# Streaming the norm before attention, moving the bias table's products, and a deeper expert pipeline

**Trace summary.** One profiled execution on the slowest core, in us unless ns is written; L12 is line 12 of the kernel. 1 busy time (PEld: TensorE's weight loads), 2 busy tenths in 40 slices (PEclk: granted clock), 3 DMA queues, 4 the chain that ended last, 5 costly groups with the idle time before them and its releaser, 6 DMA issues. The chain is left out here.

```text
span 1021.0 us, 24161 instructions
## 1 busy us (share of the span) xinstructions
PE 759.2 (74%) x7837; PEld 470.3 (46%) x7837; DVE 725.1 (71%) x1814; ACT 642.0 (63%) x1446; POOL 579.9 (57%) x743
## 2 busy tenths in 40 slices
PE   2867888888888888888888689945376522999960
PEld 2444444445445444544444334420065421888850
DVE  2586888888888888888888742679766760777757
ACT  2557888888888878888888522148433321888850
POOL 0036778777677677677687669010005674566660
PEclk8897999999999999999999889977655555999995
DMA  9009999999000000000000032030001112233317
GB/s 224 1 2 179 139 188 139 52 5 3 0 0 0 0 0 0 0 0 0 0 0 0 1 95 74 0 103 1 0 1 38 48 53 58 71 88 88 88 54 246
DMA packets 107900, 51.97 MB, mean 51 GB/s; under 512 B 42560, under 2 KB 100696, under 8 KB 107856
## 3 DMA queue, kind: packets, MB, share of 16 engines
q1 hardware_dynamic: 101472, 41.24, 30.7%
q0 software_dynamic: 4544, 9.38, 2.8%
q10 hardware_dynamic: 1840, 0.79, 0.4%
HBM read 19.40 MB, written 29.44 MB: 48 GB/s over the span
## 5 line engine op out<-in xcount | busy, mean ns | idle before, releaser
L534 DVE SCALAR_TENSOR_TENSOR l_m<-l_m,l_eta,lp_g 128x256 f32<-128x256 f32 x512 | 219.3, 475 | 36.5 <-PE lp_g L646 26.0
L383 POOL TENSOR_TENSOR s_w<-l_kw,l_m 128x512 f32<-128x512 f32 x192 | 238.3, 1280 | 10.4 <-DVE l_m L534 10.4
L480 ACT ACTIVATE l_kw<-s_w,l_keep_lr 128x256 f32<-128x256 f32 x384 | 171.3, 507 | 0.0
L1344 POOL DMA_INDIRECT f_yg<-f_yr,f_xmeta x78 | 81.9, 1050 | 54.9 <-DVE f_yr L1638 42.7
L1339 POOL DMA_INDIRECT f_xg<-f_xrow,f_place x64 | 62.5, 976 | 54.7 <-DVE f_place L1569 36.1
L1629 DVE TENSOR_TENSOR f_hs_lo<-f_hh,f_hs_hi 128x512 bf16<-128x512 f32 x78 | 50.4, 688 | 36.4 <-ACT f_hs_hi L1325 36.4
L473 ACT COPY l_wt<-lp_b 128x512 f32<-128x512 f32 x96 | 56.4, 588 | 27.8 <-PE lp_b L639 27.8
L1319 ACT ACTIVATE f_hh<-fp_v,f_bcol 128x256 f32<-128x256 f32 x156 | 61.1, 475 | 19.6 <-PE fp_v L1438 17.9
L388 POOL TENSOR_TENSOR l_kw<-s_w,l_keep 128x512 f32<-128x512 f32 x64 | 65.2, 1040 | 0.0
L639 PE MATMUL lp_b<-s_cst,s_w 128*128 128x128 f32 x384 | 62.2, 285 | 2.2 <-ACT s_w L521 1.3
L1453 PE MATMUL fp_y<-s_w_both,f_hs_hi 128*128 x312 | 55.9, 273 | 5.2 <-DVE f_hs_lo L1629 3.7
(11 more groups left out here) (311 smaller groups left out, 1946.7 us busy)
## 6 DMA issues: line engine op xcount, KB each, us to landing
f_xg<-s_pad SPq DMA_DIRECT2D x1, 17280.0 KB, 123.2
f_xt<-f_xg SPq DMA_DIRECT2D x39, 130.0 KB, 2.2
r_w<-in_L_ffn_W_dram SPq DMA_DIRECT2D x16, 256.0 KB, 4.0
s_w<-f_yg SPq DMA_DIRECT2D x16, 256.0 KB, 3.7
xs<-in_x_dram SPq DMA_DIRECT2D x8, 256.0 KB, 7.4
out_dram<-s_x SPq DMA_DIRECT2D x8, 256.0 KB, 3.1
s_xsh<-t_xl SPq DMA_DIRECT2D x4, 448.0 KB, 3.5
f_yg<-f_yr,f_xmeta POOLq DMA_INDIRECT x78
```

The lines of the kernel that those rows point to most:

```text
L383: nc.gpsimd.tensor_tensor(W[k][:, half(h), :], KW[k][:, half(h), :], M[k][:, half(h), :], ALU.add).then_inc(w_ready[k], 1)
L480: m = nc.scalar.mul(KW[k][:, b, :], W[k][:, b, :], keep_lr[:, b:b + 1])
L534: i = nc.vector.scalar_tensor_tensor(out=M[k][:, b, :], in0=M[k][:, b, :], scalar=eta[:, b:b + 1], in1=ps_g[b][:, 0:256], op0=ALU.mult, op ...
L1344: nc.gpsimd.indirect_dma_start(sb["yg"][:, :], bass.IndirectOffsetOnAxis(ap=xmeta[:, j, a, 0:1].bitcast(mybir.dt.int32), axis=0), yr[j % R ...
```

**Old kernel.**

- median of 3 runs: 1027.23 us (1026.18 to 1031.56)
- profiled execution: 1022.85 us, span 1021.0 us
- read-out begins: 586.9 us into the span
- attention's block begins: 669.9 us
- first add of the energies: 686.38 us
- expert loop's first and last matmul groups of a first layer: 863.02 and 983.06 us
- busy over the span: PE 74%, DVE 71%, ACT 63%, POOL 57%

**Reference program.**

```python
x = x + _L0_conv_ref(_gn(x), ...)     # 32 learning steps; then _mlp(final, q): h + gelu(h @ w1) @ w2, two layers
t = _to_tokens(x)                     # 4 x 1024 tokens of 128
t = t + _L1_attn_ref(_ln_t(t), ...)   # h = tanh(q + k + bh), e = h @ Wa + ba over a band of 32 keys, softmax, a @ x
t = t + _L1_ffn_ref(_ln_t(t), ...)    # 8 experts, top 2:
    # xe = xn * ln_g[e] + ln_b[e];  h = gelu(xe @ W1[e] + b1[e]);  y = h @ W2[e] + b2[e]
```

**Patch.** It has three parts. First, the norm before attention moves into the read-out: GpSimd makes the reciprocal roots of a slice's variances by a power of -0.5, VectorE norms the four tiles of slice k-7, TensorE transposes them and ScalarE copies them out, so two steps behind the statistics of that slice. Attention's block now begins with the q and k products; its clears and small loads are also made in the read-out. Second, the eight products for the bias table leave the read-out: W1 is loaded once more in attention's block, TensorE makes the products between the energy products, and VectorE's eight operations that form the table come in the experts' block, behind the routing. Third, the second layer of an expert tile and its reduce come two tiles behind the first layer, with three buffers in place of two for the split activations.

```diff
+                nc.gpsimd.memset(mhalf[:, :], -0.5).then_inc(rstd_ready, 1)
+                nc.gpsimd.memset(sb["wa"][:, :], 0.0).then_inc(sb["attn_cleared"], 1)
+
+                def root(n):
+
+                    pool.wait_ge(mv_ready, n + 1)
+                    nc.gpsimd.tensor_scalar(ve[:, 4 * n:4 * n + 4], sb["mv"][:, 4 * n:4 * n + 4, 1], 1e-5, None, ALU.add).then_inc(rstd_ready, 1)
+                    pool.wait_ge(rstd_ready, 2 * n + 2)
+                    nc.gpsimd.tensor_tensor(rstd[:, 4 * n:4 * n + 4], ve[:, 4 * n:4 * n + 4], mhalf[:, :], ALU.pow).then_inc(rstd_ready, 1)
+
                 for e in range(E):
+                    if e == E - 1:
+                        root(0)
...
+                root(1)
+                for b in (sb["wag"][:, :, :], sb["xsh"][:, :, 0, :], sb["xtail"][:, S // 128 - 1, :], sb["qp"][:, :], sb["kp"][:, :]):
+                    nc.gpsimd.memset(b, 0.0).then_inc(sb["attn_cleared"], 1)
+                root(2)
+                pool.wait_ge(sb["attn_load_wa"], 16 * B)
+                pool.wait_ge(sb["attn_cleared"], 6)
+                for r in range(WIN // 4):
+                    m = nc.gpsimd.tensor_copy(sb["wag"][:, r, B * r:B * r + B], sb["wa"][:, :])
+                m.then_inc(sb["wag_ready"], 1)
+                for n in range(3, N):
+                    root(n)
...
+                    if 7 <= k:
+                        n = k - 7
+                        act.wait_ge(xl_turned, n + 1)
+                        nc.scalar.copy(xlf[:, 512 * n:512 * n + 512], ps_t[:, :]).then_inc(xlf_ready, 1)
...
-                    if k in (3, 4, 6, 8):
-                        for e in range(2 * (3, 4, 6, 8).index(k), 2 * (3, 4, 6, 8).index(k) + 2):
-                            pe.wait_ge(cleared, 7)
-                            pe.wait_ge(load_w[e % 4], 32 * (e // 4 + 1))
-                            nc.tensor.matmul(ps_b[0:NSPLIT, 0:H], lnb3[:, NSPLIT * e:NSPLIT * e + NSPLIT], w1[e % 4][:, :],
-                                             start=e == 0, stop=e == E - 1).then_inc(hb_done, 1)
...
+                    if 7 <= k:
+                        n = k - 7
+                        pe.wait_ge(xl_ready, 4 * n + 4)
+                        if n >= 1:
+                            pe.wait_ge(xlf_ready, n)
+                        for i in range(4):
+                            m = nc.tensor.transpose(ps_t[:, 128 * i:128 * i + 128], xl[:, 4 * n + i, :], ident)
+                        m.then_inc(xl_turned, 1)
...
+                def normed(n):
+
+                    dve.wait_ge(rstd_ready, 2 * n + 3)
+                    for t in range(4 * n, 4 * n + 4):
+                        nc.vector.tensor_scalar(xl[:, t, :], sb["x1"][:, t, :], sb["mv"][:, t, 0:1], rstd[:, t:t + 1],
+                                                ALU.subtract, ALU.mult).then_inc(xl_ready, 1)
+
+                for k in range(1, N + 7):
...
+                    if 7 <= k:
+                        normed(k - 7)
...
+                for f in range(E):
+                    sp.dma_start(w1[f][:, :], inp["L1_ffn_W1"][f]).then_inc(bias_in, 16)
...
-                act.wait_ge(ve, 1)
-                nc.scalar.activation(std[:, :], std[:, :], ACT.Sqrt).then_inc(std_ready, 1)
-                for g in range(NT // 4):
-                    act.wait_ge(xl_turned, g + 1)
-                    nc.scalar.copy(xlf[:, 512 * g:512 * g + 512], ps[g % 2][:, :]).then_inc(xlf_ready, 1)
...
+                act.wait_ge(bias_done, E)
+                nc.scalar.copy(bb[:, 0:H], ps[0][0:3 * E, 0:H]).then_inc(bias_in, 1)
...
-                for g in range(NT // 4):
-                    pe.wait_ge(xl_ready, 4 * g + 4)
-                    if g >= 2:
-                        pe.wait_ge(xlf_ready, g - 1)
-                    for i in range(4):
-                        m = nc.tensor.transpose(ps[g % 2][:, 128 * i:128 * i + 128], xl[:, 4 * g + i, :], ident)
-                    m.then_inc(xl_turned, 1)
...
+                    if r == 2:
+                        pe.wait_ge(bias_in, 16 * E + 48)
+                    if r >= 2:
+                        for f in range(*((0, 2), (2, 4), (4, 5), (5, 6), (6, 7), (7, 8))[r - 2]):
+                            nc.tensor.matmul(ps[0][0:3 * E, 0:H], lnb3[:, 3 * E * f:3 * E * f + 3 * E], w1[f][:, :],
+                                             start=f == 0, stop=f == E - 1).then_inc(bias_done, 1)
...
-                nc.vector.tensor_scalar(std[:, :], mv[:, :, 1], 1e-5, None, ALU.add).then_inc(ve, 1)
-                dve.wait_ge(std_ready, 1)
-                nc.vector.reciprocal(rstd[:, :], std[:, :]).then_inc(rstd_ready, 1)
-                dve.wait_ge(rstd_ready, 1)
-                for n in range(NT):
-                    nc.vector.tensor_scalar(xl[:, n, :], sb["x1"][:, n, :], mv[:, n, 0:1], rstd[:, n:n + 1],
-                                            ALU.subtract, ALU.mult).then_inc(xl_ready, 1)
...
-                    if j >= 2:
-                        act.wait_ge(y_done, j - 1)
+                    if j >= 3:
+                        act.wait_ge(y_done, j - 2)
                     for p in range(2):
                         act.wait_ge(h_ready, NH * j + 2 * p + 2)
-                        nc.scalar.copy(hs[j % 2][0][:, 2 * p:2 * p + 2, :], hh[j % 2][:, 2 * p:2 * p + 2, :]).then_inc(h_hi, 1)
+                        nc.scalar.copy(hs[j % 3][0][:, 2 * p:2 * p + 2, :], hh[j % 2][:, 2 * p:2 * p + 2, :]).then_inc(h_hi, 1)
...
+                pe.wait_ge(tab, E + 8)
...
-                for j in range(NJ + 1):
+                for j in range(NJ + 2):
...
-                    if j >= 1:
-                        i = j - 1
+                    if j >= 2:
+                        i = j - 2
...
-                                nc.tensor.matmul(p, hs[i % 2][0][:, h, 128 * a:128 * a + 128], w, start=(a, h) == (0, 0), stop=False)
-                                nc.tensor.matmul(p[:, 0:128], hs[i % 2][1][:, h, 128 * a:128 * a + 128], w[:, 0:128], start=False, stop=False)
+                                nc.tensor.matmul(p, hs[i % 3][0][:, h, 128 * a:128 * a + 128], w, start=(a, h) == (0, 0), stop=False)
+                                nc.tensor.matmul(p[:, 0:128], hs[i % 3][1][:, h, 128 * a:128 * a + 128], w[:, 0:128], start=False, stop=False)
...
+                def bias(i):
+                    if i == 0:
+                        dve.wait_ge(bias_in, 16 * E + 48 + 1 + 48)
+                        return nc.vector.tensor_tensor(bb[:, 0:H], bb[:, 0:H], b1r[:, :], ALU.add)
...
+                for i in range(8):
+                    if i >= 1:
+                        dve.wait_ge(tab, E + i)
+                    bias(i).then_inc(tab, 1)
...
-                    if j >= 1:
-                        i = j - 1
+                            nc.vector.tensor_tensor(hs[j % 3][1][:, 2 * p:2 * p + 2, :], hh[j % 2][:, 2 * p:2 * p + 2, :],
+                                                    hs[j % 3][0][:, 2 * p:2 * p + 2, :], ALU.subtract).then_inc(h_lo, 1)
+                    if j >= 2:
+                        i = j - 2
```

More of the change, by code:

```diff
@@ L746, in read_out @@
         z = [buf(f"z{i}", [128, 512]) for i in range(2)]
-        bst = buf("bst", [128, NT, 6])
+        bst, rstd, xl = buf("bst", [128, NT, 6]), buf("rstd", [128, NT]), sb["xl"]
+        ve, mhalf = buf("ve", [128, NT]), buf("mhalf", [128, 4])
+        xlf = sb["qf"][:, :, :, :].rearrange("p b t c -> p (b t c)")
+        rstd_ready, xl_ready, xl_turned, xlf_ready = (sb[n] for n in ("rstd_ready", "xl_ready", "xl_turned", "xlf_ready"))
         w1g = [buf(f"w1g{i}", [128, H]) for i in range(2)]
         w1, w2 = ([buf(f"w{k}{i}", [128, H]) for i in range(4)] for k in (1, 2))
-        colp, lnb3 = buf("colp", [128, 2 * E]), buf("lnb3", [128, NSPLIT * E])
-        b1r, bb = buf("b1r", [NSPLIT, H]), buf("bb", [NSPLIT, H + 128])
-        bs = [buf(f"bs{i}", [NSPLIT, H + 128], BF16) for i in range(3)]
+        colp, lnb3 = buf("colp", [128, 2 * E]), sb["lnb3"]
         limi, jobi = buf("limi", [128, E, 16], mybir.dt.int32), buf("jobi", [128, 2 * B * S // 256 + E - 1], mybir.dt.int32)
-        hb_done, tab, b_in, counted = sem("r_hb"), sem("r_tab"), sem("r_bin"), sem("r_count")
+        counted = sem("r_count")
         col_in, load_w = sem("r_col"), [sem(f"r_lw{i}") for i in range(4)]
@@ L757, in read_out @@
         ps_a0, ps_a1 = (ctx.enter_context(nc.psum_tensor("rp_a" + n, [128, 1024], F32)) for n in "01")
-        ps_h, ps_z, ps_x, ps_b = (ctx.enter_context(nc.psum_tensor("rp_" + n, [128, 512], F32)) for n in "hzxb")
+        ps_h, ps_z, ps_x, ps_t = (ctx.enter_context(nc.psum_tensor("rp_" + n, [128, 512], F32)) for n in "hzxt")
         wf_sum, wf_ready = sem("r_wfsum"), sem("r_wf")
@@ L778, in _ @@
                 for e in range(E):
[L779 to L782, removed]
                     if e >= 4:
                         sp.wait_ge(w_lo, 2 * (e - 3))
-                        sp.wait_ge(hb_done, e - 3)
```

(83 more changed lines are left out.)

14 lines of the change are left out of this document (4 added, 10 removed).

**Effect.** The kernel now needs 1.9% less time.

The changed kernel takes 1009.62 us (median of 8 runs, 1006.47 to 1010.38) against 1029.38 us before (8 runs, 1025.47 to 1031.56): a ratio of 0.981 with a 95% interval of 0.9792 to 0.9829, so 17.6 to 21.4 us less. The profiled execution has a span of 1005.6 us.

The account below looks back on a forecast made before the run. A serial path from read-out to energies, TensorE in the read-out and the nearly full expert loop set the time; 13 to 14 us at the seam, 0.5 us lost, 3 to 4 us in the loop: about 17 off 1027.2, 1010.5 us (1005 to 1018).

Parts of the forecast that it names:

- of 5 us less on TensorE only 2 reach the end: Read-out: 7.6 us of bias products leave, four transpose sets at 0.60 us come; 2 us count, VectorE's tail then limiting.
- the table, "some 5 us" on VectorE's tail: Read-out's end: some 5 us of table operations leave VectorE, set against the 4 to 5 us that the norm leaves there.
- the streamed norm, 12 us moved under the read-out: Between read-out and energies: norms, root and block entry, some 12 us of the serial path, move under the read-out.
- 4 to 5 us: Read-out's tail: last slices' norms (about 1.1 us each), a GpSimd root, one set of transposes and a copy come back.
- 13 to 14 us: The seam of read-out and attention: the predicted sum of savings there, 13 to 14 us.
- The forecast loss of 0.5 us: Energies: VectorE's adds (1.2 us each) set the pace; moved bias products lose 0.5 us by late loads and low clock.
- The feared low clock: Energies: low clock makes the bias products stretch this stage; part of the 1033 us case; chance of slower 0.03.
- a slow power operation on GpSimd: Read-out: slow powers make VectorE, then TensorE wait every step; part of the 1033 us case; chance of slower 0.03.
- the table's operations are free behind the routing: Experts' block: the table's operations go where VectorE waits 21.9 us for the scattered rows, so they cost nothing.
- 3 to 4 us in the expert loop: Expert loop: two tiles of slack remove the 3.7 us wait for low parts, perhaps less; 3 to 4 us saved.
- 8.3 us that it puts down to issue: Expert loop, ahead of the second layers: 8.3 us of TensorE's time are issue, which the change leaves.
- a shorter drain: End of the expert loop: two tiles of slack shorten the drain slightly, within the 3 to 4 us.

**Why the prediction was right, and where its parts were wrong.**

The prediction said 1010.5 us with a range of 1005 to 1018 us; the kernel took 1009.62 us against 1029.38 us before, a ratio of 0.981 (0.9792 to 0.9829). The sum was right, and the shares in it were not. Part of the closeness is luck: the forecast was 17 us off 1027.2 us; in the runs beside the result the kernel before took 1029.38 us, and 17.6 to 21.4 us came off. Below, the read-out is the stage of the learned network's products, and the seam is the time from its start to the first add of the attention's energies.

**The main cause is the bias products and their table leaving the read-out.** With that part alone the kernel took 1011.66 us, a ratio of 0.9859 (0.9824 to 0.9893) to runs of the kernel before beside it (1024.88 us): some 14 us of the 20. The read-out is bound by TensorE, busy for 40.00 of 40 us in its middle, before and after. With the eight products and the table moved TensorE's busy time up to VectorE's last add fell from 70.19 to 61.71 us, and the stretch from 74.53 to 65.66 us. With the table's operations alone moved the kernel gained 2.7 us (ratio 0.9974, 0.995 to 0.9998), 3.6 us of it by the trace up to the energies; the other 8.1 us there are the eight products.

**Wrong: that of 5 us less on TensorE only 2 reach the end, "since the tail on VectorE then becomes the limit".** The 5 us were 7.6 us of products less four sets of transposes. The tail on VectorE, which is the statistics and norms of the last slices, follows TensorE and does not take its place. With the norm in one piece the products brought the last add forward by 8.1 us (73.77 to 65.66 us), and the stretch behind it stayed the same (5.74 and 5.75 us), so all of it reached the end. With the norm streamed as well, TensorE's last long product comes 6.7 us earlier than before, and VectorE's norms hold up the add behind it by 0.6 us.

**Wrong in size: the table, "some 5 us" on VectorE's tail.** Its eight operations do take 5.3 us, but four of them stood ahead of the last add, where VectorE mostly had time. Moving them was worth 3.6 us: 2.8 us behind the last add and 0.8 us ahead of it.

**Wrong in size: the streamed norm, 12 us moved under the read-out for "4 to 5 us" that come back.** The 12 us did go (12.1 us between the start of attention's block and the first q product). What came back was 6.8 us behind the last add, where VectorE is busy for 9.5 us with statistics and norms of the last slices; 1.7 us ahead of it, 1.2 us of them on TensorE for the transposes and 0.6 us on VectorE; and 1.4 us because the q and k products now follow a stretch in which TensorE was busy for only 5.3 of 12.6 us. They ran at a granted clock of 0.74 and took 5.76 us, where before they took 4.32 us at 1.00, the 2.4 GHz level. So the streamed norm, forecast at 7 to 8 us, was worth 2.2 us at the seam on top of the moved products, and nothing that could be measured in the whole kernel (1012.17 us with it, 1011.66 us without, four runs each).

The errors cancel, and that is luck. Too little was counted for the products (2 us net of the transposes, where 6 to 7 us came) and too much for the norm and the table. The terms as written add up to 14 to 15 us, the prediction wrote 13 to 14 us, and 13.6 us were measured.

**Right: the products cost nothing among the energies.** That stage took 51.89 us against 52.03 us. VectorE's adds set its pace (busy 44.5 us), and TensorE, busy for 23.0 us before, had room for 7.8 us of products. The forecast loss of 0.5 us did not come. The feared low clock was the other way round: with the products between them the granted clock of the stage was 0.83 in place of 0.73, and the 128 energy products took 18.8 us in place of 21.9 us. The other danger that the prediction named, a slow power operation on GpSimd, did not come either: it took 1.04 us, and VectorE waited for it once, 0.48 us. Its price of 1033 us was not worked out from any row.

**Nearly right: the table's operations are free behind the routing.** The first expert tile waits for the scatters of the rows, not for VectorE. But from the last place to the last scatter passed 21.2 us in the three kernels with products and table moved and 20.95 us with the table alone, against 20.4 us in the three without, since some scatters beside these operations were longer.

**Right in size, wrong in its terms: 3 to 4 us in the expert loop.** With the second layers two tiles behind as the only change the kernel took 1021.01 us (ratio 0.9956, 0.994 to 0.9972), and the loop up to the first gather 127.4 us in place of 131.2 us (130.5 to 130.6 us in the other kernels without this part). The prediction counted only the 3.7 us that the profile calls a wait for the low parts, and left out 8.3 us that it puts down to issue ahead of the second layers. These too were waits for the low parts: two tiles behind they are 1.2 us, while with a third buffer and no more distance they stay (11.9 us in the whole loop, 10.9 us there before) and the time is that of before (ratio 1.0008, 0.9981 to 1.0035). So every tile takes 2.96 us where every second one took 3.23 us, and the steady loop won 6.4 us (5.7 us against those other kernels). And where the prediction saw a shorter drain, it is 2.5 us longer: the last three tiles' reduces come close together, and their six scatters queue on GpSimd at 1.26 us each.

What stays open: the streamed norm without the moved products was not tried, since the read-out uses all eight banks of PSUM and the transposes sit in the one that held the products. So the shares of 8.1, 3.6 and 2.2 us hold in this order, with the norm streamed last. The 0.9 us at the gather's end are within what differs between executions (25.9 to 26.8 us over seven profiles).

**What to carry to other kernels.**

Where one engine is busy through a whole stage, try first which of its busy microseconds can go to a stage that another engine paces: here all 8.1 us of them reached the end, whatever tail followed. Filling a serial stretch into a pipeline moved it only in part, 2.2 us of 12.1 us: count what the last steps leave behind on the slowest engine of the tail, what the work adds to the engine that binds the pipeline, and what the granted clock of TensorE is after a thinner tail. Idle time with the label issue, right behind the end of an operation whose result is read, may be a wait: here more distance to the producer removed it, and another buffer did not. Before a difference of 2 us between two traces is given to a change, compare the stages that both kernels share: here one execution of seven was 1.5 us faster in a stage that the change did not touch.

**What the runs showed of the hardware.**

The four norms of one slice took 1.08 us on VectorE while GpSimd was idle or made a root, and 2.52 us at 640.07 us, while GpSimd split weights in operations of 1.16 us; in the kernel with the same norms but the second layers one tile behind the norms of this place took 2.53 us. The Trainium skill has a rule that bears on this ("GPSIMD Engine Reference", section "1. Specifications"): GpSimd's interfaces to SBUF are shared with VectorE, with contention in some of VectorE's modes and with two SBUF inputs. The norms agree in direction; which mode they ran in no run here shows.

GpSimd's scatters, 0.96 us each as a rule, took as much as 1.22 us beside VectorE's table operations in the changed kernel, and one took 1.48 us with the table alone moved. That VectorE's operations cause it is not shown: in the latter kernel four scatters beside the same operations took 0.96 us, and single scatters of 1.2 to 1.4 us stand in the kernel before too, without them.

The power of -0.5 over 128x4 values on GpSimd took 1.04 us, where the addition on the same values took 0.23 us. Two steps of distance hid it everywhere but in the last slice (0.48 us).

More work on TensorE made the work beside it faster. The granted clock of the energies' stage is 0.73 in the four kernels without the bias products there and 0.83 to 0.84 in the three with them (7.8 us more for TensorE), and one energy product took 714 ns in place of 818 ns in the mean.

The granted clock at the start of the experts' block differed between executions that run the same steps there. It was 0.50 in two stretches of 5 us with the norm streamed, 0.85 and 0.84 with it in one piece, and that moved the first group of places by 1.6 us. In the kernel before, with the table alone moved and with three buffers alone it rose to 0.75 only some 10 us into the block, and the first group came no earlier than at 0.50. What set it differently no run here shows.
